# Selective scan and mixture of experts on one core: silu in pairs on ScalarE for the shared expert

## Chip, core and metric

The kernel runs on one core of a Trainium2 chip. The metric is the time of one execution in device microseconds (us), the median of several runs; lower is better. The core has TensorE (PE, matmuls into PSUM banks), VectorE (DVE), ScalarE (ACT, functions by table), GpSimd (POOL), a queue of SyncE (SP) that issues the DMAs, and 16 DMA engines.

## What is computed

The reference is one layer: a selective scan, a layer norm, a mixture of experts with a shared expert, and a layer norm. Input x has 4 sequences of 512 tokens with 256 channels; the scan has 16 states a channel.

```python
xp = einsum('bld,pd->blp', x, W_x)              # delta_p (64), B (16), C (16)
delta = softplus(einsum('blr,dr->bld', delta_p, W_dt) + b_dt)
A_bar = exp(einsum('bld,dn->bldn', delta, A))   # A = -exp(A_log)
h_t = A_bar_t * h_(t-1) + delta_t * B_t * x_t   # over the 512 tokens
y_t = sum_n h_t * C_t
x = layernorm(x + y + x * D)
# mixture of experts over 2048 tokens
scores = softmax(top_2(x @ router_w))           # 8 experts
routed = sum over the 2 experts of scores * (silu(x @ w1_g) * (x @ w1_u)) @ w2
shared = silu(x @ w_gate) * (x @ w_up) @ w_down # w_gate, w_up: 256 x 1024
out = layernorm(x + routed + shared)
```

The change is in `silu(x @ w_gate) * (x @ w_up)` of the shared expert.

## The kernel before

**The scan.** A partition holds one of 16 states of one of 8 channels, so a sequence has NG = 32 steps n of 128 partitions by 512 tokens. A step has four parts: ScalarE makes the decay exp(A delta) into one of three PSUM banks `da` (L788; it waits for the scan of three steps before, which frees the bank), VectorE runs the recurrence with one scan instruction (L911; it waits for the decay, and for GpSimd's product of four steps before), GpSimd multiplies the state by C (`hc`, L1263), and TensorE sums over the states, four steps at a time (`sum_quad`, L497 to L508; in the loop at every n with n % 4 == 3). Every four steps VectorE also makes the drive delta B x of the next four, one product of 128 x 2048 (`drive`, L894), from rows that SP's queue loads two drives ahead.

**The work beside it.** While sequence b is scanned, what sequence b - 1 still needs runs between the steps: its layer norm (turn0, turn1), its transposes (back0, back1), the router's logits, the choice of experts on VectorE (tokens, first, second, ranks, ex, rows), the scatter of its token rows to the experts' lists on GpSimd (scatter0 to 7), and the shared expert. Tables written by hand say behind which step n an engine does which piece: `TENSOR_AT`, `SCALAR_AT`, `VECTOR_AT`, `POOL_AT` (L73 to L87). Each engine does its pieces in that order and waits for each by semaphores: an engine that waits for a piece also holds the scan's work behind it. For the last sequence the same pieces run behind the scan, in an order given by `AFTER` (L112) for TensorE and by calls of `post(LAST, ...)` for the others.

**The shared expert.** Its 1024 inner channels are cut into NI = 8 pieces. For piece i TensorE fills a bank with g_i = x @ w_gate and one with u_i = x @ w_up, six matmuls of 512 columns each (L558; weights and x are split into a high and a low part). Since silu(g) = 0.5 g (1 + tanh(g / 2)), ScalarE makes tanh(g / 2) into `th` (two places, L753), and VectorE makes two products: "u" (L993) act = (th + 1) u, and "v" (L999) act = 0.5 g act. Exp and tanh need no table load between them. Then `down0` and `down1` multiply act by w_down in pieces (L569).

**The banks.** Beside the scan there are three working banks, and `BANK` (L64) gives each piece its bank; `count_uses` (L120) numbers the uses of each bank in TensorE's order. `fill` waits until the use before has been drained, `filled` waits for the matmuls, `drained_by` marks a bank as read. g's bank is drained by v, u's by u. Behind the scan seven banks are taken in rotation.

**Behind the scan** come the last sequence's pieces, then 39 blocks of 128 tokens through the experts (up L639, silu L847, product L1141, down L658), added into the output rows by GpSimd's indirect DMAs, and the last layer norm.

Of the kernel before, what the change touches and what calls it, by code (L numbers as in the profile page):

```python
# [65 lines left out]
BANK |= {"logits": 1, "C": 2} | {f"g{i}": 2 - i % 2 for i in range(NI)} | {f"u{i}": 0 for i in range(NI)}  # L66
# [11 lines left out]
SCALAR_AT = {3: ["dp"], 4: ["z0"], 5: ["z1"], 6: ["soft"], 7: ["log"], 9: ["turn0", "turn1"], 11: ["back0", "back1"],  # L78
             14: ["logits"], 15: ["g0"], 16: ["twin"], 17: ["g1"], 19: ["g2"], 20: ["ex"], 21: ["g3"], 23: ["g4"],
             25: ["g5"], 27: ["g6"], 29: ["g7"], 31: ["C"]}  # L80
VECTOR_AT = {5: ["turn0", "turn1"], 9: ["down0"], 11: ["back0", "back1"], 14: ["down1"], 15: ["tokens", "first"],
             16: ["u0", "second"], 17: ["v0"], 18: ["u1"], 19: ["v1"], 20: ["u2", "ranks"], 21: ["ex", "rows", "v2"],
             22: ["u3"], 23: ["v3"], 24: ["u4"], 25: ["v4"], 26: ["u5"], 27: ["v5"], 28: ["u6"], 29: ["v6"],
             30: ["u7"], 31: ["v7"]}
# [35 lines left out]
def count_uses():  # L120

    held, uses = [0] * NWORK, {}

    def use(m, name, k):
        held[k] += 1
        uses[m, name] = (k, held[k])

    for name in PREP + FIRST_QUAD:
        if name in BANK:
            use(0, name, BANK[name])  # L130
    for b in range(NB):
        for n in range(NG):
            for m, name in side_steps((TENSOR_0, TENSOR_AT), b, n):
                name, _, piece = name.partition(".")
                if piece in ("", "0") and name in BANK:
                    use(m, name, BANK[name])
    k = 1
    for m, name in AFTER:
        name, _, piece = name.partition(".")
        if name != "quad" and piece in ("", "0"):  # L140
            use(m, name, k)
            k = (k + 1) % NWORK
    return uses, held
# [15 lines left out]
def program(nc, A, out):  # L159
# [10 lines left out]
    with ExitStack() as ctx:  # L170
# [186 lines left out]
        th_ready = sem("th_ready")  # L357
# [93 lines left out]
        def _(pe):  # L451
# [58 lines left out]
            def post(m, name):  # L510
# [50 lines left out]
                else:  # L561
# [4 lines left out]
                    for k in range(piece % 2 * NI // 2, (piece % 2 + 1) * NI // 2):  # L566
                        if i == 0 and t == 0:
                            drain_of(pe, m, f"g{k}")
# [117 lines left out]
        def _(se):  # L686
# [30 lines left out]
            def post(m, name):  # L717
# [28 lines left out]
                else:  # L746
# [6 lines left out]
                    act_(th[:, i % 2, :], w[:, :], ACT.Tanh, scale=0.5).then_inc(th_ready, 1)  # L753
# [70 lines left out]
            for name in ("g0", "ex", "g1", "twin"):  # L824
                post(LAST, name)
# [56 lines left out]
        def _(ve_):  # L882
# [32 lines left out]
            def post(m, name):  # L915
# [73 lines left out]
                elif name[0] == "u":  # L989
                    i = int(name[1:])  # L990
                    ve_.wait_ge(th_ready, NI * m + i + 1)
                    w = filled(ve_, m, name)
                    drained_by(nc.vector.scalar_tensor_tensor(out=act[:, i, :], in0=th[:, i % 2, :], scalar=1.0,  # L993
                                                              in1=w[:, :], op0=ALU.add, op1=ALU.mult), m, name)
                elif name[0] == "v":
                    i = int(name[1:])
                    drain_of(ve_, m, f"u{i}")
                    w = filled(ve_, m, f"g{i}")
                    drained_by(nc.vector.scalar_tensor_tensor(out=act[:, i, :], in0=w[:, :], scalar=0.5,  # L999
                                                              in1=act[:, i, :], op0=ALU.mult, op1=ALU.mult),  # L1000
                               m, f"g{i}")
# [64 lines left out]
            for name in ("tokens", "first", "second", "u0", "ex", "ranks", "rows"):  # L1066
                post(LAST, name)
            for name in ("v0", "u1", "v1"):
                post(LAST, name)
# [43 lines left out]
            for i in range(2, NI):  # L1113
                post(LAST, f"u{i}")
                post(LAST, f"v{i}")
# [438 lines left out]
```

## Time and profile before

| | |
|---|---|
| time, median of 3 runs | 612.68 us (610.47 to 614.22) |
| the profiled execution | 609.64 us, with a span of 607.8 us from first to last instruction |
| TensorE busy | 476.8 us (78%) |
| VectorE busy | 420.1 us (69%) |
| GpSimd busy | 295.7 us (49%) |
| ScalarE busy | 236.9 us (39%) |
| scans L911 | 128 x 1210 ns |
| drives L894 | 31 x 2275 ns |
| decays L788 | 120 x 689 ns |
| u L993, v L999 | 32 x 667 ns, 32 x 671 ns |
| tanh L753 | 32 x 595 ns |
| ACT_TABLE_LOAD | 10 in all, 1283 ns each |

The page gives the busy time of each engine, the span in 40 equal slices with the busy share in tenths, the chain of work that ended last, and the costliest groups of instructions with what ended the idle time ahead of them. The scan runs from about 23 us to 326 us, the last sequence's pieces to about 379 us, the experts to about 568 us. The times in all views count from the start of the span. A row of a timeline is: start in us, duration in us, engine, line, operation, what it writes and reads, and in square brackets the idle time ahead of it and what ended it. The durations of neighbours overlap a little; the pitch of starts is what one costs in a row.

### The profile page before, as it was taken

The page shows a single profiled execution, that of the slowest core. Times are in us where ns is not written, and L with a number is a line of the kernel's source. Part 1 is how long each engine was busy: PE and PEld are TensorE (multiplying, and loading weights), DVE is VectorE, ACT ScalarE, POOL GpSimd, SP SyncE. Part 2 cuts the span into 40 slices and gives each one's busy share as a digit, 9 for nine tenths or more (in the row PEclk, how much of TensorE's full clock was granted, in tenths as well). Part 3 has the DMA queues.
Part 4 walks back from the last instruction along what each step waited for, and adds up shares of the span by engine and source line. Part 5 has one row for each costly group of instructions (what it writes and reads, how often), then busy time and mean ns, then how long its engine had stood idle before and what let it go on. Part 6 is the DMA issues. An engine that isn't in the chain of part 4 may idle for free.

```text
span 607.8 us, 8014 instructions
## 1 busy us (share of the span) xinstructions
PE 476.8 (78%) x1950; PEld 316.4 (52%) x1950; DVE 420.1 (69%) x571; ACT 236.9 (39%) x402; POOL 295.7 (49%) x258
## 2 busy tenths in 40 slices
PE   6882547758878678777788999799999999999600
PEld 1320002425445444554546688588888888888500
DVE  0699879998999989999897688554443443444135
ACT  3548537623375434353342433423222222222104
POOL 0266979934979439774484050033333333333414
PEclk9995566787999879798799999999999999999855
DMA  8799999997999969999927855477677777776394
GB/s 317 241 285 282 292 299 274 274 310 190 273 250 277 275 160 273 262 250 293 307 77 273 331 140 172 134 164 166 163 174 160 168 167 155 162 161 162 60 285 138
DMA packets 96507, 133.70 MB, mean 220 GB/s; under 512 B 13632, under 2 KB 53696, under 8 KB 95168
## 3 DMA queue, kind: packets, MB, share of 16 engines
q1 hardware_dynamic: 89312, 123.84, 72.7%
q0 software_dynamic: 7152, 9.34, 8.6%
q8 instruction: 19, 0.31, 0.2%
q14 instruction: 24, 0.20, 0.1%
HBM read 105.47 MB, written 31.24 MB: 225 GB/s over the span
## 4 chain that ended last, share of the span: by engine, by line
PE 35%; DMA 5%; POOL 5%; issue 3%; DVE 3%; ACT 1%; POOLq 0%; DVEq 0%; SPq 0%; ACTq 0%
PE bank L639 15%; PE bank L658 10%; PE bank L558 4%; PE bank L569 3%; POOL hc L1263 2%; DMA act_quarters<-ab 2%; DMA abp<-act_quarters 1%; PE bank L622 1%; POOL slots L1248 1%; DMA fin<-acc_rows 1%; DMA acc_rows<-ob,lst 1%; POOL fin_rs L1200 1%; DVE aT L1151 1%; PE bank L506 0%; ACT w L816 0%
## 5 line engine op out<-in xcount | busy, mean ns | idle before, releaser
L1263 POOL TENSOR_TENSOR hc<-h,cc 128x512 f32<-128x512 f32 x128 | 161.2, 1277 | 102.8 <-DVE h L911 76.0
L911 DVE TENSOR_TENSOR_SCAN h<-bank,wide_dx 128x512 f32<-128x512 f32 x128 | 151.0, 1210 | 7.1 <-ACT bank L788 3.9
L639 PE MATMUL bank<-w,xbT 128*128 x468 | 117.7, 400 | 1.7 <-DVE ab L1141 1.0
L788 ACT ACTIVATE bank<-wide_delta,aneg 128x512 f32<-128x512 f32 x120 | 80.5, 689 | 46.0 <-DVE h L911 44.5
L639 PEld LDWEIGHTS bank<-w,xbT 128*128 128x128 f32 x468 | 85.2, 188 | 19.5 <-issue 2.6
L1151 DVE STREAM_TRANSPOSE aT<-abp 128x512 f32<-128x512 f32 x38 | 41.8, 1099 | 63.9 <-DMA abp<-act_quarters 60.8
L658 PE MATMUL bank<-w,aT 128*128 x312 | 75.9, 387 | 4.0 <-DVE aT L1151 3.9
L1286 POOL DMA_INDIRECT acc_rows<-ob,lst x20 | 31.2, 1560 | 95.6 <-ACT ob L856 92.1
L894 DVE TENSOR_TENSOR wide_dx<-wide_dx,bank 128x2048 f32<-128x2048 f32 x31 | 70.5, 2275 | 6.9 <-DMA wide_dx<-delta_rows 6.5
L658 PEld LDWEIGHTS bank<-w,aT 128*128 128x128 f32 x312 | 59.6, 193 | 15.9 <-issue 6.7
L558 PE MATMUL bank<-xhi,wg_hi 128*128 128x512 f32 x128 | 48.9, 466 | 22.2 <-DVE act L993 15.5
L569 PE MATMUL bank<-wd,act 128*128 128x256 f32 x256 | 60.9, 392 | 1.8 <-DVE act L993 1.8
L1286 POOL DMA_INDIRECT odd_rows<-ob,lst x19 | 29.7, 1562 | 60.7 <-ACT ob L856 60.7
L856 ACT ACTIVATE ob<-bank,lst 128x256 f32<-128x256 f32 x39 | 18.5, 475 | 102.9 <-PE bank L658 102.9
L569 PEld LDWEIGHTS bank<-wd,act 128*128 128x128 f32 x256 | 49.1, 196 | 13.9 <-DVE act L993 3.7
L1141 DVE TENSOR_TENSOR ab<-bank,sg 128x512 f32<-128x512 f32 x38 | 26.2, 690 | 38.0 <-ACT sg L847 21.8
L506 PE MATMUL bank<-hc,pack 128*32 128x512 f32 x256 | 44.3, 771 | 9.3 <-POOL hc L1263 9.2
L753 ACT ACTIVATE th<-bank 128x512 f32<-128x512 f32 x32 | 19.0, 595 | 79.9 <-PE bank L558 75.2
L558 PEld LDWEIGHTS bank<-xhi,wg_hi 128*128 128x128 f32 x128 | 23.1, 208 | 47.0 <-DVE act L993 26.7
L558 PE MATMUL bank<-xlo,wg_hi 128*128 128x512 f32 x128 | 43.7, 425 | 0.0
L558 PE MATMUL bank<-xhi,wg_lo 128*128 128x512 f32 x128 | 43.6, 424 | 0.0
L1248 POOL DMA_INDIRECT slots<-xe,pos x32 | 32.5, 1014 | 9.5 <-issue 6.4
(146 smaller groups left out, 528.0 us busy)
## 6 DMA issues: line engine op xcount, KB each, us to landing
wide_dx<-delta_rows SPq DMA_DIRECT2D x124, 256.0 KB, 6.0
wide_delta<-delta_rows SPq DMA_DIRECT2D x120, 256.0 KB, 7.0
act_quarters<-ab SPq DMA_DIRECT2D x38, 256.0 KB, 3.1
abp<-act_quarters SPq DMA_DIRECT2D x38, 256.0 KB, 3.0
w<-in_w SPq DMA_DIRECT2D x6, 1024.0 KB, 8.5
xb<-slots SPq DMA_DIRECT2D x39, 128.0 KB, 2.3
w_raw<-in_w SPq DMA_DIRECT2D x8, 512.0 KB, 4.9
odd_rows<-in_empty SPq DMA_DIRECT2D x1, 2176.0 KB, 18.5
```

The source lines that it names most:

```text
L506: mm = nc.tensor.matmul(yp[32 * q:32 * q + 32, :], col("ysel")[:, (k % 4) * 32:(k % 4) * 32 + 32], hc[:, (4 * k + q) % 8, :], start=False, ...
L558: mm = nc.tensor.matmul(w[:, :], a[:, side, k, i * P:(i + 1) * P], x[:, k, :], start=(t == 0), stop=(t == len(terms) - 1))
L569: mm = nc.tensor.matmul(w[:, t * D:(t + 1) * D], act[:, k, (2 * i + t) * P:(2 * i + t + 1) * P], wd[:, k, :], start=(k == 0), stop=(k == N ...
L639: mm = nc.tensor.matmul(dst[i % 2][:, :], xbT[:, i % 2, x, k, :], w1_flat[:, ds(base + ((w * DT + k) * 2 + half) * INTER, INTER)], start=( ...
L658: mm = nc.tensor.matmul(out_p[i % 2][:, 0:D], aT[:, i % 2, k * P:(k + 1) * P], w2_flat[:, ds(base + k * D, D)], start=(k == 0), stop=(k == ...
L788: act_(decay, delta, ACT.Exp, scale=aneg[:, n:n + 1]).then_inc(decay_ready, 1)
L894: tt(out=at_[:, :, :], in0=at_[:, :, :], in1=wide_b, op=ALU.mult).then_inc(bx_ready, 8 if k == 1 else 4)
L911: nc.vector.tensor_tensor_scan(out=h[:, n % 4, :], data0=da[(NG * b + n) % 3][:, :], data1=wide[1][(NG * b + n) // 4 % RING][:, n % 4, :], ...
L1151: nc.vector.transpose(aT[:, i % 2, :].rearrange("p (k t c) -> p c k t", c=4, t=QU), abp[:, i % 2, :, :].rearrange("p c (k t) -> p c k t", ...
L1248: po.indirect_dma_start(out=slot_d, in_=xe[:, k, t, :], in_offset=None, out_offset=bass.IndirectOffsetOnAxis(ap=pos[:, m, k, t:t + 1], axis=0)
L1263: po.tensor_tensor(out=hc[:, n % 8, :], in0=h[:, n % 4, :], in1=cc[:, b % 2, :], op=ALU.mult).then_inc(hc_ready, 1)
L1286: po.indirect_dma_start(out=(acc_d, odd_d)[i % 2], in_=ob[:, i % 2, :], in_offset=None, compute_op=ALU.add, out_offset=bass.IndirectOffset ...
```

## The change

ScalarE makes silu(g) itself into `th`, and drains g's bank by that; VectorE has one product a piece, act = th u. Silu and exp are in different tables (in the profile a load stands ahead of the first silu of L847). The gates are taken in pairs: in `SCALAR_AT` "g0, g1" stand behind step 16, "g2, g3" behind 21, "g4, g5" behind 25 and "g6, g7" behind 29, so that there is one load ahead of a pair and one behind it. "twin" goes ahead of the first pair. TensorE fills both gates of a pair ahead of its two u, and "ranks" comes ahead of g2; B, C and down0.0 move by one or two steps. VectorE's u moves to steps 17, 18, 22, 24, 26, 27, 30 and 31, and its "ranks" from step 20 to 18. The three banks rotate by pairs (`PAIR_BANKS`): g2 takes the bank that ranks had before it, u1 that of g0, u3 that of g2, u5 that of g4, u7 that of g6. Behind the scan ScalarE does "ex" ahead of g0, so that one load leads into silu's table, and the experts' silu finds it there.

```diff
--- before.py
+++ after.py
@@ -63,7 +63,11 @@
 
 BANK = {"down0": 0, "dp": 1, "z0": 2, "z1": 1, "down1": 0, "turn0": 2, "turn1": 1, "back0": 1, "back1": 2,
         "logits": 0, "C": 1, "x0": 0, "x1": 2, "x2": 0, "x3": 2, "tokens": 1, "ranks": 0}
-BANK |= {"logits": 1, "C": 2} | {f"g{i}": 2 - i % 2 for i in range(NI)} | {f"u{i}": 0 for i in range(NI)}
+
+PAIR_BANKS = [(2, 0, 1), (0, 1, 2), (1, 2, 0), (2, 0, 1)]
+BANK |= {"logits": 1, "C": 0}
+BANK |= {f"g{2 * j + i}": PAIR_BANKS[j][i] for j in range(NI // 2) for i in range(2)}
+BANK |= {f"u{2 * j + i}": PAIR_BANKS[j][2 - 2 * i] for j in range(NI // 2) for i in range(2)}
 NWORK = 7
 NRAW = 4
 
@@ -72,16 +76,15 @@
 LATE = ["down0.1", "down0.2", "down0.3", "down0", "down1"] + [f"down1.{k}" for k in range(4)]
 TENSOR_AT = {0: ["dp"], 1: ["z0"], 2: ["z1"], 4: ["turn0", "turn1"], 5: ["down0.1", "down0.2"], 6: ["down0.3"],
              9: ["back0", "back1"], 10: ["down1.0", "down1.1"], 11: ["down1.2"], 12: ["logits", "down1.3", "g0"],
-             13: ["tokens", "u0"], 14: ["g1"], 15: ["u1"], 16: ["g2"], 17: ["u2"], 18: ["ranks", "g3"],
-             19: ["u3"], 20: ["g4"], 21: ["u4"], 22: ["g5"], 23: ["u5"], 24: ["g6"], 25: ["u6"], 26: ["g7"],
-             27: ["u7"], 28: ["C"], 29: ["B"], 30: ["down0.0"]}
+             13: ["tokens"], 14: ["g1"], 15: ["u0"], 16: ["u1"], 17: ["ranks"], 18: ["g2"], 19: ["g3"], 20: ["u2"],
+             22: ["u3"], 23: ["g4"], 24: ["g5"], 25: ["u4"], 26: ["u5"], 27: ["g6"], 28: ["g7"], 29: ["u6", "B"],
+             30: ["u7", "C"], 31: ["down0.0"]}
 SCALAR_AT = {3: ["dp"], 4: ["z0"], 5: ["z1"], 6: ["soft"], 7: ["log"], 9: ["turn0", "turn1"], 11: ["back0", "back1"],
-             14: ["logits"], 15: ["g0"], 16: ["twin"], 17: ["g1"], 19: ["g2"], 20: ["ex"], 21: ["g3"], 23: ["g4"],
-             25: ["g5"], 27: ["g6"], 29: ["g7"], 31: ["C"]}
+             14: ["logits"], 15: ["twin"], 16: ["g0", "g1"], 18: ["ex"], 21: ["g2", "g3"], 25: ["g4", "g5"],
+             29: ["g6", "g7"], 31: ["C"]}
 VECTOR_AT = {5: ["turn0", "turn1"], 9: ["down0"], 11: ["back0", "back1"], 14: ["down1"], 15: ["tokens", "first"],
-             16: ["u0", "second"], 17: ["v0"], 18: ["u1"], 19: ["v1"], 20: ["u2", "ranks"], 21: ["ex", "rows", "v2"],
-             22: ["u3"], 23: ["v3"], 24: ["u4"], 25: ["v4"], 26: ["u5"], 27: ["v5"], 28: ["u6"], 29: ["v6"],
-             30: ["u7"], 31: ["v7"]}
+             16: ["second"], 17: ["u0"], 18: ["ranks", "u1"], 21: ["ex", "rows"], 22: ["u2"], 24: ["u3"], 26: ["u4"],
+             27: ["u5"], 30: ["u6"], 31: ["u7"]}
 POOL_AT = {6: ["rstd"], 9: ["delta"], 11: ["dx"], 18: ["tok"], 22: ["score", "rows", "scatter0"],
            23: ["scatter1"], 24: ["scatter2"], 25: ["scatter3"], 26: ["scatter4"], 27: ["scatter5"], 28: ["scatter6"],
            29: ["scatter7"]}
@@ -127,7 +130,7 @@
 
     for name in PREP + FIRST_QUAD:
         if name in BANK:
-            use(0, name, BANK[name])
+            use(0, name, 2 if name == "C" else BANK[name])
     for b in range(NB):
         for n in range(NG):
             for m, name in side_steps((TENSOR_0, TENSOR_AT), b, n):
@@ -354,7 +357,6 @@
         scattered = sem("scattered")
 
 
-        th_ready = sem("th_ready")
         sums_out = sem("sums_out")
         info_ready = sem("info_ready")
         pads_ready = sem("pads_ready")
@@ -565,7 +567,7 @@
                     t = piece // 2
                     for k in range(piece % 2 * NI // 2, (piece % 2 + 1) * NI // 2):
                         if i == 0 and t == 0:
-                            drain_of(pe, m, f"g{k}")
+                            drain_of(pe, m, f"u{k}")
                         mm = nc.tensor.matmul(w[:, t * D:(t + 1) * D],
                                               act[:, k, (2 * i + t) * P:(2 * i + t + 1) * P], wd[:, k, :],
                                               start=(k == 0), stop=(k == NI - 1))
@@ -750,7 +752,7 @@
                         drain_of(se, m, f"u{i - 2}")
                     elif m > 0:
                         drain_of(se, m - 1, f"u{i + NI - 2}")
-                    act_(th[:, i % 2, :], w[:, :], ACT.Tanh, scale=0.5).then_inc(th_ready, 1)
+                    drained_by(act_(th[:, i % 2, :], w[:, :], ACT.Silu), m, name)
 
             def take_y(b, dt):
                 se.wait_ge(y_quads, NQ * b + 4 * dt + 4)
@@ -821,7 +823,7 @@
             for name in ("turn0", "turn1", "back0", "back1", "logits"):
                 post(LAST, name)
             split(4)
-            for name in ("g0", "ex", "g1", "twin"):
+            for name in ("ex", "g0", "g1", "twin"):
                 post(LAST, name)
             for j in range(5, E):
                 split(j)
@@ -988,17 +990,9 @@
                                             op=ALU.add).then_inc(posf_ready, 1)
                 elif name[0] == "u":
                     i = int(name[1:])
-                    ve_.wait_ge(th_ready, NI * m + i + 1)
+                    drain_of(ve_, m, f"g{i}")
                     w = filled(ve_, m, name)
-                    drained_by(nc.vector.scalar_tensor_tensor(out=act[:, i, :], in0=th[:, i % 2, :], scalar=1.0,
-                                                              in1=w[:, :], op0=ALU.add, op1=ALU.mult), m, name)
-                elif name[0] == "v":
-                    i = int(name[1:])
-                    drain_of(ve_, m, f"u{i}")
-                    w = filled(ve_, m, f"g{i}")
-                    drained_by(nc.vector.scalar_tensor_tensor(out=act[:, i, :], in0=w[:, :], scalar=0.5,
-                                                              in1=act[:, i, :], op0=ALU.mult, op1=ALU.mult),
-                               m, f"g{i}")
+                    drained_by(tt(out=act[:, i, :], in0=th[:, i % 2, :], in1=w[:, :], op=ALU.mult), m, name)
                 else:
                     i = int(name[4])
                     in_place = m >= REST
@@ -1063,9 +1057,7 @@
             for name in ("back0", "back1"):
                 post(LAST, name)
             post(REST, "down1")
-            for name in ("tokens", "first", "second", "u0", "ex", "ranks", "rows"):
-                post(LAST, name)
-            for name in ("v0", "u1", "v1"):
+            for name in ("tokens", "first", "second", "ex", "u0", "ranks", "rows", "u1"):
                 post(LAST, name)
 
 
@@ -1112,7 +1104,6 @@
             nc.vector.tensor_scalar_add(info[:, 1, :], btc[:, 7, :], float(E * REGION)).then_inc(info_ready, 1)
             for i in range(2, NI):
                 post(LAST, f"u{i}")
-                post(LAST, f"v{i}")
             for j in range(4, 12):
                 split(j)
             post(LAST, "down0")
```

## Rows read from the trace of the kernel before

**Rows 1.** Stretches: length, busy us (instructions) of PE, PEld, DVE, ACT, POOL, PEclk, DMA, GB/s
```profile
122.45:165.62 43.17, 32.43 (x124) 18.41 (x117) 40.10 (x52) 14.69 (x26) 25.52 (x24) 0.88 0.91 255
200.57:243.90 43.33, 32.87 (x125) 18.68 (x125) 40.09 (x52) 15.59 (x27) 25.67 (x25) 0.88 0.89 231
278.68:325.77 47.09, 35.57 (x140) 20.76 (x138) 43.21 (x53) 17.28 (x27) 29.06 (x27) 0.86 0.71 221
216.20:221.90 5.70, 5.70 (x18) 2.84 (x19) 4.45 (x12) 2.39 (x4) 0.71 (x1) 0.50 0.17 48
225.46:243.90 18.44, 16.25 (x66) 8.90 (x65) 18.26 (x19) 8.45 (x15) 16.33 (x15) 1.00 0.99 266
249.90:257.00 7.10, 7.04 (x23) 6.05 (x24) 6.98 (x10) 2.77 (x5) 5.23 (x5) 0.57 0.98 246
```

**Rows 2.** Groups by line and form: count, busy us, mean ns, idle before
```profile
L1141 DVE TENSOR_TENSOR ab<-bank,sg 128x512 f32<-128x512 f32 x38 | 26.2, 690 | 38.0 <-ACT sg L847 21.8 <-PE bank L639 12.8 <-issue 3.0
L847 ACT ACTIVATE sg<-bank 128x512 f32<-128x512 f32 x39 | 23.3, 598 | 34.2 <-PE bank L639 34.2
...
L999 DVE SCALAR_TENSOR_TENSOR act<-bank,act 128x512 f32<-128x512 f32 x32 | 21.5, 671 | 0.2
```

**Rows 3.** Timeline of ScalarE, exp to ln and back in sequence 2
```profile
178.48 1.28 ACT L710 ACT_TABLE_LOAD   x1
179.78 1.06 ACT L710 ACTIVATE lnt<-lnt 128x1024 f32<-128x1024 f32 x1
180.85 1.28 ACT L788 ACT_TABLE_LOAD   x1
```

**Rows 4.** Timeline of VectorE, second half of sequence 2, and experts' start
```profile
202.95 1.22 DVE L911 TENSOR_TENSOR_SCAN h<-bank,wide_dx 128x512 f32<-128x512 f32 x1
204.09 0.66 DVE L993 SCALAR_TENSOR_TENSOR act<-th,bank 128x512 f32<-128x512 f32 x1
...
204.88 0.81 DVE L954 TENSOR_TENSOR eq<-lg,mx 128x32 f32<-128x32 f32 x1
...
206.70 1.22 DVE L911 TENSOR_TENSOR_SCAN h<-bank,wide_dx 128x512 f32<-128x512 f32 x1
...
216.41 0.75 DVE L977 TENSOR_TENSOR offs<-offs,bank 128x8 f32<-128x8 f32 x4 [0.40 <-PE bank L549]
...
217.42 1.22 DVE L911 TENSOR_TENSOR_SCAN h<-bank,wide_dx 128x512 f32<-128x512 f32 x1
...
220.37 1.22 DVE L911 TENSOR_TENSOR_SCAN h<-bank,wide_dx 128x512 f32<-128x512 f32 x1 [0.49 <-ACT bank L788]
223.13 0.69 DVE L993 SCALAR_TENSOR_TENSOR act<-th,bank 128x512 f32<-128x512 f32 x1 [1.55 <-PE bank L558]
...
380.68 4.63 DVE L1053 TENSOR_TENSOR w<-w_raw,w 128x1024 fp32r<-128x1024 f32 x4 [0.49 <-ACT w L816]
```

**Rows 5.** Timeline of TensorE, around 216 us and behind the scan
```profile
216.21 1.20 PE L558 MATMUL bank<-xhi,wg_hi 128*128 128x512 f32 x2
...
219.05 1.94 PE L506 MATMUL bank<-hc,pack 128*32 128x512 f32 x8
220.91 1.19 PE L558 MATMUL bank<-xhi,wg_hi 128*128 128x512 f32 x2
...
349.37 0.73 PE L558 MATMUL bank<-xhi,wg_hi 128*128 128x512 f32 x2 [0.68 <-DVE act L999]
```

**Rows 6.** Timeline of GpSimd, second half of sequence 2
```profile
204.38 1.27 POOL L1263 TENSOR_TENSOR hc<-h,cc 128x512 f32<-128x512 f32 x1 [4.85 <-DVE h L911]
...
221.19 3.79 POOL L1263 TENSOR_TENSOR hc<-h,cc 128x512 f32<-128x512 f32 x3 [8.36 <-PE bank L506]
...
227.35 1.29 POOL L1263 TENSOR_TENSOR hc<-h,cc 128x512 f32<-128x512 f32 x1
...
229.85 1.30 POOL L1263 TENSOR_TENSOR hc<-h,cc 128x512 f32<-128x512 f32 x1
```

**Rows 7.** Chain of work that ended last, behind the scan: start, us, what
```profile
349.37 15.66 PE bank L558 x66
```

## The prediction

> **What bounds the kernel now.** I read the page first (VectorE is at 9 tenths in nearly every slice of the scan, ScalarE far below), then stretches by steps of the scan, then the timelines of VectorE, TensorE, ScalarE and GpSimd in one second half of a sequence, and last the chain of waits. Each sequence has 32 scan steps. The change works in the second halves (from the drive of step 16 to the next sequence's drive) of sequences 1, 2 and 3, and in the part behind the scan. Those halves take 43.17 and 43.33 us, and the last one, up to GpSimd's last product, 47.09 us [rows 1]. In the first two VectorE is busy for 40.1 us and ScalarE for 15 [rows 1]: VectorE sets the pace, and what it loses counts. What idles it there is step 22 above all: 0.49 us for ScalarE's decay and 1.55 us for the matmuls of u3 [rows 4]. The last half is different at its end: there GpSimd, which alternates a product hc with a scatter, is the last to be done. Behind the scan TensorE sets the time, with 66 gate matmuls in one run of 15.66 us [rows 7].
>
> **What the change removes.** Eight "v" products a sequence. One takes 671 ns [rows 2]; the instruction behind such a product starts 0.58 us after it. Eight are 4.64 us a sequence, on the engine that sets the pace. The "u" product has v's form now (671 ns) and becomes one product of th and a bank; the nearest row of that form, L1141, is 690 ns [rows 2]. That is 0.02 us each at most, taken as nothing. Silu takes 598 ns [rows 2], no more than tanh did (595 ns in the table of the profile), so the function itself costs nothing.
>
> **What it adds: two table loads a pair.** The trace has the same kind of switch for ln: a load of 1.28 us, the ln 1.30 us behind the load's start, and the load back 0.01 us behind the ln's end [rows 3]. So a switch is 1.30 us, and a pair stands on ScalarE for 1.30 + 0.5 + 0.6 + 1.30 = 3.7 us between two decays. Decay n+1 stands behind it, and VectorE's scan n+1 waits for that. The cover: with three decay banks ScalarE can be three steps ahead, and any four steps in a row hold one drive (from 200.57, where the half starts, to 202.95: 2.38 us) and scans of 1.14 us [rows 1, 4]. That is 3 x 1.14 + 2.38 = 5.8 us, against 3.7 and two decays of 0.7: 5.1. A pair whose banks are full when ScalarE comes to it is hidden; one that ScalarE has to wait for is not, and then the switch back shows too.
>
> **Pair by pair, on the times of sequence 2.** *Pair 0* (behind decay 16): its cover is longer still, as VectorE does "second" between scans 16 and 17. Hidden. One thing is not gained here: eq of "second" took 0.81 us and ended at 205.69, when GpSimd's product ended (204.38 + 1.27) [rows 4, 6]; I read it as held by that product. Without u0 ahead of it, it is held as long, so scan 17 stays at 206.70, and u0 now comes behind it (+0.58).
>
> *Pair 1* (behind decay 21) is the tight one. g2 takes the bank of "ranks" now, so its matmuls wait until VectorE has read the ranks: 206.70 + 1.14 + 0.58 (u0) + 1.14 (scan 18) + 1.0 (ranks, from 216.41 to 217.42) [rows 4] = 210.6. TensorE has nothing but "ranks" to do between u1 and that, a wait like that ahead of the row at 216.21, behind which it ran at a granted clock of 0.50 (the 1.2 GHz level) for 5.7 us [rows 1]: 2.84 us for a gate (216.21 to 219.05) and 1.86 for the quad (219.05 to 220.91) [rows 5]. The same again gives g2 at 213.45 and the quad at 215.3; g3 begins slow and ends fast, 1.95 us by estimate from a gate of 2.84 and one of 1.42 (6 x 15.66 / 66, rows 7): 217.25. ScalarE: silu to 217.9, load to 219.2, decay 22 to 219.9. VectorE: u1 to 211.1, scan 19 to 212.25, drive 20 to 214.6, scans 20 and 21 to 216.9, scores and rows to 217.6 (218.5 if "rows" is held by a product). Scan 22 waits until 219.95: a stall of 2.3 us, in place of 0.49 + 1.55. In the old timeline it starts at 220.37.
>
> *Pair 2:* u2 behind scan 22, scan 23, drive 24, scan 24, u3 and scan 25 end at 228.1. TensorE does u2 and u3 to 220.1, waits for ScalarE's copy of y behind decay 23 (219.9 + 0.65 + 0.55 = 221.1), does the quad and its diagonal (2 us) and g4 and g5 (1.42 each, at the 1.00 clock of the stretch from 225.46 [rows 1]): 226.0. Silu, load, decay 26: 228.6, a stall of 0.5 us. *Pair 3:* u4 (its bank is read at 226.95) to 228.4, u5 229.8, quad 230.9, g6 and g7 to 233.8; decay 30 is ready at 236.4 and scan 30 due at 236.7. Hidden. u7 ends at 240.15, so the half takes 240.15 - 200.57 = 39.6 us.
>
> **The sum.** Sequence 1: 43.17 - 39.6 = 3.6 us. Sequence 2: 43.33 - 39.6 = 3.75. Sequence 3 ends through GpSimd: hc of step 22 ends at 222.4 instead of 221.19 + 3.79 = 224.98 [rows 6]; from there it goes product, scatter at 2.50 us a step (227.35 to 229.85) [rows 6] whatever VectorE does, so the gain is 2.6, not 3.7. Behind the scan TensorE waited 0.68 us at 349.37 for v0 [rows 5], for the bank of g0; now silu frees that bank, behind "ex" and one load, and I take the 0.7 as gained (bounds: nothing, and 0.7). The load ahead of the experts' first silu goes away, but VectorE splits weights from 380.68 to 385.31 [rows 4] and takes that silu only then: nothing; without that cover 1.3. The other matmuls stay. Total: 3.6 + 3.75 + 2.6 + 0.7 = 10.65 us. The profiled execution becomes 609.64 - 10.65 = 599.0. It lies 3.0 us below the median of the runs shown, 612.68, so of the runs I expect 612.68 - 10.65 = 602.0 us. One per cent, about what a measurement of this kernel can tell from no change, is 6.1 us.
>
> **Bounds.** For pair 1: at 1.00 throughout, g3 ends at 214.5 and decay 22 at 217.1, and scan 22 follows VectorE at 217.6 to 218.5: 1.5 to 2.3 us better a half, and pair 2 loses its 0.5, some 2.5 x 3 = 7.5 us: 594.5. If g3 is slow to its end (2.84), 0.9 worse a half: 604.7. Whether the load into silu's table waits for the bank or runs ahead of it moves pair 2 alone, by 0.35 a half. The first halves keep their order; GpSimd comes into them 3.7 - 2.6 = 1.1 us later against VectorE, which needs its product of four steps before, and none is taken as waited for.
>
> **Rivals.** *TensorE stays slow (slower than before).* Place: u2 to g5. The gates come in bursts behind waits now, and in the 7.1 us from 249.90 the clock was 0.57 [rows 1] though TensorE was busy for 7.04 of it. At 1.2 GHz a gate costs 2.84 instead of 1.42. If that holds to g5, g3 ends at 218.2, u3 at 223.9, quad 4 at 227.6, g5 at 233.3 and decay 26 at 235.9 instead of 228.6: 7.3 us a half, 3.6 worse than before, 3 x 3.6 - 0.7 = 10 us: 623. It decides from about three slow gates beyond g3 on (3 x 1.42 is a half's gain). Against it: 1.00 from 225.46 to 243.90 [rows 1] with 16.25 of 18.44 us busy.
>
> *The switch costs more than its row.* At twice 1.30, pairs 1 and 2 come 1.3 us later each and pair 3 up to 1.0; in the last half only pair 1 counts. Some 3 of the 10.65 us remain: 609.5, no difference to tell. For it speaks only that ln's switches are the only ones amid decays; against it, that these show no gap [rows 3]. The Trainium skill (ScalarE: Activation LUTs, What ACT_TABLE_LOAD costs) states 1283 ns for the load and some 1380 ns of drain, 2.66 us for a switch, by which the time would be that of this rival, and its section on table sets asks for all work of one set before a switch, which this change breaks 24 times in the scan. The trace agrees with the 1283 ns and shows no drain.
>
> *The transfers become the bound.* The DMA engines are busy for 0.89 of sequence 2's half [rows 1]; 0.89 x 43.33 = 38.6 us is just under the new 39.6, so a little more work or a queue in the wrong order shows. With a loss of 5 us or more in all: 607 to 612, no difference. Against it: the half moved 231 GB/s, and its end from 225.46 on 266 [rows 1].
>
> *The covers hold everywhere* (TensorE fast at pair 1): 594.5.
>
> **How the numbers follow.** Forecast 0.58; covers hold 0.08; dearer switch 0.08; transfers 0.11; TensorE slow 0.15. Faster by over 1%: 0.58 + 0.08 = 0.66. Within 1%: 0.08 + 0.11 = 0.19. Slower: 0.15. The range leaves out the slow case and little else: 594 to 612; the forecast's own is 597 to 606.
>
> **What would show it.** 24 more loads of 1.28 us in the scan, each ACTIVATE within 0.05 us behind its load; second halves of 39 to 40 us; VectorE's waits for decay 22 and 26, about 2.3 and 0.5 us; g2 right behind the ranks at a granted clock of 0.5; GpSimd's last product 10 us earlier; no wait of TensorE at g0's bank behind the scan. It is wrong if scan 17 or 30 waits for a decay by more than 1 us, if the first halves grow, if a switch takes over 1.4 us, or if u2 to g5 run at 0.5.

## The result

The changed kernel takes 608.69 us (median of 20 runs, 602.48 to 614.17) where the kernel before takes 613.36 us (20 runs beside them, 606.22 to 618.0). The ratio is 0.9923, with a 95% interval of 0.9896 to 0.9951: a gain of 0.77%, some 4.7 us, in place of the 10.65 us forecast. By the bound of 1% this is "within 1%". The time lies inside the range, 6.7 us above the predicted one. Ratios and intervals are taken over each kernel's faster executions, those within 1.5% of its fastest; the profiled ones of e6 and e7 are not among them, so no cause below rests on their lengths.

Two lines of the page of the changed kernel. VectorE's busy time fell by 14.9 us and ScalarE's rose by 32.3 us, as 32 products went and 24 loads came. The scans' wait for ScalarE's decays rose all the same, from 3.9 to 10.5 us.

```profile
PE 477.6 (79%) x1950; PEld 317.7 (52%) x1950; DVE 405.2 (67%) x539; ACT 269.2 (44%) x426; POOL 295.9 (49%) x258
L913 DVE TENSOR_TENSOR_SCAN h<-bank,wide_dx 128x512 f32<-128x512 f32 x128 | 150.2, 1210 | 14.0 <-ACT bank L790 10.5
```

Stretches of the changed kernel, in the columns of [rows 1]: the three second halves, then three stretches of TensorE outside them.

```profile
119.13:158.84 39.71, 28.28 (x116) 16.39 (x117) 36.92 (x44) 22.64 (x32) 25.25 (x24) 0.87 0.99 271
195.93:236.41 40.48, 31.01 (x125) 18.00 (x124) 36.93 (x45) 24.40 (x34) 25.42 (x24) 0.87 0.88 227
274.14:318.54 44.40, 32.79 (x136) 20.37 (x135) 40.02 (x45) 27.42 (x35) 29.09 (x27) 0.87 0.77 235
163.80:167.80 4.00, 3.93 (x11) 0.79 (x11) 4.00 (x3) 0.53 (x1) 3.95 (x4) 0.50 1.06 310
256.60:262.50 5.90, 5.85 (x18) 5.07 (x19) 5.90 (x7) 4.09 (x7) 4.12 (x4) 0.50 1.07 267
318.50:325.80 7.30, 7.21 (x25) 4.57 (x26) 2.27 (x2) 0.60 (x1) 0.04 (x1) 0.62 0.85 295
```

The halves took 3.46, 2.85 and 2.69 us less than in [rows 1], where 3.6, 3.75 and 2.6 were forecast. The last three rows are the news: there TensorE is at 1.2 GHz (0.50), or partly so (0.62). The stretches of the kernel before that begin with the same matmuls ran at full clock:

```profile
170.60:173.70 3.10, 3.05 (x12) 0.75 (x12) 3.10 (x3) 1.40 (x3) 3.10 (x4) 1.00 0.85 204
264.00:270.00 6.00, 5.87 (x34) 4.34 (x35) 6.00 (x7) 3.98 (x7) 4.22 (x4) 1.00 1.07 250
325.70:331.00 5.30, 5.23 (x31) 3.93 (x32) 2.28 (x3) 0.75 (x2) 0.02 (x1) 1.00 0.78 283
```

TensorE's timeline of the changed kernel at these places, with the end of g2's wait for "ranks" first:

```profile
205.68 1.22 PE L560 MATMUL bank<-xhi,wg_hi 128*128 128x512 f32 x2 [3.48 <-DVE rk L980]
...
163.87 2.04 PE L483 MATMUL bank<-dps,pack 64*128 64x512 f32 x2 [2.27 <-ACT dps L694]
165.84 1.93 PE L508 MATMUL bank<-hc,pack 128*32 128x512 f32 x8
...
251.03 1.06 PE L508 MATMUL bank<-hc,pack 128*32 128x512 f32 x8
256.65 1.94 PE L529 MATMUL bank<-pack,xe 128*128 128x128 f32 x8 [4.56 <-ACT xe L727]
258.39 5.73 PE L571 MATMUL bank<-wd,act 128*128 128x256 f32 x16
...
318.59 1.94 PE L508 MATMUL bank<-hc,pack 128*32 128x512 f32 x8 [3.10 <-POOL hc L1254]
320.46 5.50 PE L571 MATMUL bank<-wd,act 128*128 128x256 f32 x16
```

And of the kernel before:

```profile
170.65 1.09 PE L481 MATMUL bank<-dps,pack 64*128 64x512 f32 x2 [1.53 <-ACT dps L692]
...
264.13 1.06 PE L527 MATMUL bank<-pack,xe 128*128 128x128 f32 x8 [3.06 <-ACT xe L725]
265.03 3.62 PE L569 MATMUL bank<-wd,act 128*128 128x256 f32 x16
...
325.77 1.07 PE L506 MATMUL bank<-hc,pack 128*32 128x512 f32 x8
326.77 3.72 PE L569 MATMUL bank<-wd,act 128*128 128x256 f32 x16
```

z0 is released 5.03 us behind the drive that starts the first half in both kernels (163.87 - 158.84, 170.65 - 165.62). back0 is released at 20.24 and 20.23 us (from 236.41 and 243.90). Only TensorE comes there earlier. So its gap is longer (2.27 us for 1.53, 4.56 for 3.06), and behind it the same matmuls take nearly twice as long. The last quad is alike: TensorE has nothing left that its order puts ahead of the quad, waits 3.10 us for GpSimd, and the quad and the 16 matmuls behind it cost 0.87 + 1.78 = 2.65 us more. VectorE's timeline shows who pays in the first halves; the rows from 212.62 to 224.95, of a second half, are read further down:

```profile
170.21 1.22 DVE L913 TENSOR_TENSOR_SCAN h<-bank,wide_dx 128x512 f32<-128x512 f32 x1 [0.95 <-ACT bank L790]
...
192.83 1.10 DVE L956 TENSOR_TENSOR eq<-lg,mx 128x32 f32<-128x32 f32 x1
193.97 1.20 DVE L958 TENSOR_TENSOR key<-eq,pack 128x32 f32<-128x32 f32 x1
...
212.62 1.19 DVE L985 TENSOR_TENSOR pr<-oh,rk 128x64 f32<-128x64 f32 x1
215.21 1.22 DVE L913 TENSOR_TENSOR_SCAN h<-bank,wide_dx 128x512 f32<-128x512 f32 x1 [1.15 <-ACT bank L790]
...
224.95 1.22 DVE L913 TENSOR_TENSOR_SCAN h<-bank,wide_dx 128x512 f32<-128x512 f32 x1 [1.60 <-ACT bank L790]
...
269.80 0.69 DVE L1007 TENSOR_TENSOR sums<-bank,xe 128x512 f32<-128x512 f32 x1 [3.42 <-PE bank L571]
```

The row at 269.80 waited 0.46 us before (274.32). The waits at 215.21 and 224.95 are those of scans 22 and 26.

**The balance.** e1 and e2 below are one more profile of each kernel; "first half" is from the drive of step 0 to that of step 16.

| stage, us | before, e1 | after, e2 | mean change |
|---|---|---|---|
| second half of sequence 1 | 43.17, 43.35 | 39.71, 40.54 | -3.1 |
| second half of sequence 2 | 43.33, 43.44 | 40.48, 39.31 | -3.5 |
| second half of sequence 3, to GpSimd's last product | 47.04, 46.30 | 44.40, 44.39 | -2.3 |
| first half of sequence 2 | 34.95, 34.97 | 37.09, 37.19 | +2.2 |
| first half of sequence 3 | 34.78, 37.58 | 37.73, 36.49 | +0.9 |
| from GpSimd's last product to the last sequence's gates | 15.12, 15.12 | 17.77, 17.76 | +2.65 |
| these gates to the experts' first product | 44.60, 44.60 | 43.45, 43.44 | -1.15 |

That is 10.05 us gained and 5.75 given back, -4.3 in all, beside the -4.7 of the medians. The 0.9 of sequence 3 is less than the two profiles of one kernel differ there, so it is not shown to come from the change. What is left out scatters: the way to step 16 of sequence 1 is between 118.15 and 126.97 us in the profiles of this study, mostly by the pitch of sequence 0's steps, and the experts, from their first product to the end, take 221.56 to 226.44 (e4 aside, 215.33). The changed kernel's two profiles are the longest there, 226.44 and 224.27 against 222.36 and 222.49 before; the kernels made from it, with the same code there, take 221.56 to 223.87, so this is counted as scatter, which two profiles can't prove. By what is left out the two profiled spans of each kernel have the same mean, 606.9 us (607.8 and 606.0; 606.2 and 607.6), so only the medians tell the kernels apart.

### The profile page after: what moved, and what is told of

Same layout as the page of the kernel before. It is cut to its first block and busy times, and to the rows that moved or that the text cites. A ratio compares the mean times of both kernels' runs of the same rounds, so it can differ in the third digit from the quotient of the medians.

```text
span 606.2 us, 7971 instructions
## 1 busy us (share of the span) xinstructions
PE 477.6 (79%) x1950; PEld 317.7 (52%) x1950; DVE 405.2 (67%) x539; ACT 269.2 (44%) x426; POOL 295.9 (49%) x258
## 5 line engine op out<-in xcount | busy, mean ns | idle before, releaser
L913 DVE TENSOR_TENSOR_SCAN h<-bank,wide_dx 128x512 f32<-128x512 f32 x128 | 150.2, 1210 | 14.0 <-ACT bank L790 10.5
L641 PEld LDWEIGHTS bank<-w,xbT 128*128 128x128 f32 x468 | 85.2, 188 | 19.4 <-issue 2.6
L571 PE MATMUL bank<-wd,act 128*128 128x256 f32 x256 | 64.1, 407 | 0.2 <-DVE act L995 0.2
L571 PEld LDWEIGHTS bank<-wd,act 128*128 128x128 f32 x256 | 51.6, 207 | 14.2 <-issue 4.2
L560 PE MATMUL bank<-xhi,wg_hi 128*128 128x512 f32 x128 | 45.6, 438 | 14.0 <-DVE rk L980 10.4
L560 PE MATMUL bank<-xlo,wg_hi 128*128 128x512 f32 x128 | 41.7, 408 | 0.0
L560 PE MATMUL bank<-xhi,wg_lo 128*128 128x512 f32 x128 | 41.5, 406 | 0.0
L849 ACT ACTIVATE sg<-bank 128x512 f32<-128x512 f32 x39 | 23.3, 599 | 34.5 <-PE bank L641 34.5
```

The lines of the kernel that those rows point to most:

```text
L560: mm = nc.tensor.matmul(w[:, :], a[:, side, k, i * P:(i + 1) * P], x[:, k, :], start=(t == 0), stop=(t == len(terms) - 1))
L571: mm = nc.tensor.matmul(w[:, t * D:(t + 1) * D], act[:, k, (2 * i + t) * P:(2 * i + t + 1) * P], wd[:, k, :], start=(k == 0), stop=(k == N ...
L641: mm = nc.tensor.matmul(dst[i % 2][:, :], xbT[:, i % 2, x, k, :], w1_flat[:, ds(base + ((w * DT + k) * 2 + half) * INTER, INTER)], start=( ...
L913: nc.vector.tensor_tensor_scan(out=h[:, n % 4, :], data0=da[(NG * b + n) % 3][:, :], data1=wide[1][(NG * b + n) // 4 % RING][:, n % 4, :], ...
```

## The experiments

The theory ("clock" in the expectations): the second halves gained nearly as forecast, and about half of it is given back where TensorE falls to 1.2 GHz behind gaps that grew. The rivals: the table loads cost more than forecast ("load"), the experts' part is longer ("experts"), or new waits for banks cost the time. "Tail" below is the way from GpSimd's last product to the last sequence's gates.

**Both kernels again** (no edit).

> The kernel before once more, for a second profile. If the stages are properties of the program, its second halves are 43.2 to 43.6 us, its first halves 34.8 to 35.5, 15.1 us lie between GpSimd's last product of the scan and the last gates, and the experts take 222 to 223 us; the way to step 16 of sequence 1 varies by several us with the transfers. Ratio 1.00.

> The changed kernel once more, for a second profile. Clock theory: the long first halves (37.1 and 37.7 us) and the 17.8 us behind the scan come from TensorE's lower clock behind gaps that the program makes, so at least the 17.8 comes again, and back0 of sequence 3 is slow again if its gap is as long. Experts theory: 226 us again. Chance of one run: 222 to 223 us for the experts, as in all kernels of the first job.

607.77 and 609.43 us, one run each. What is constant over the two profiles of a kernel is in the table. The first half of sequence 3 is not: in e1 the kernel before has the slow back0 too, and VectorE waits 3.25 us at its sums:

```profile
247.72 5.86 PE L569 MATMUL bank<-wd,act 128*128 128x256 f32 x24
...
260.15 1.94 PE L527 MATMUL bank<-pack,xe 128*128 128x128 f32 x8 [4.72 <-ACT xe L725]
```

In the first profile of before the 24 down matmuls ahead of it took 7.50 us, for 5.86 here, at the lower clock (0.57, [rows 1]), and so the gap was only 3.06: there a slow stretch made the next gap shorter. So the kernel before has this loss too, and the 0.9 us between the means is not told from scatter. In e2 the gap ahead of back0 is 3.50 us; back0 itself ran at full clock (1.07 us), and the 16 downs behind it took 5.31.

**Keep TensorE busy in the gaps** (e3): matmuls of a zero block, added to a bank, so that nothing changes in what is computed; one ahead of z0 (`m >= 2`), three ahead of each back0 beside the scan, two ahead of the last quad.

```diff
+            def idle_work(count):
+                for _ in range(count):
+                    nc.tensor.matmul(yp[0:64, :], ident[0:64, 64:128], xT[0:64, 0, 0:L], start=False, stop=False)
```

> The changed kernel with TensorE kept busy in three gaps by matmuls that add zero to the bank of y: one ahead of z0, three ahead of back0 (sequences 1 to 3), two ahead of the last quad. Clock theory: what the second halves gain is given back because TensorE runs dry in these gaps and works at 1.2 GHz behind them. Then the first half of sequence 2 falls from 37.1 to about 36 us and that of sequence 3 from 37.7 to about 35, the way from GpSimd's last product of the scan to the last gates from 17.8 to about 15.3, the second halves stay at 39.7 to 40.5, and the time is 6 us under the changed kernel: ratio to the kernel before about 0.982. Load theory: the missing time is that of the 24 table loads; the zero matmuls change nothing, 0.992. Experts theory: the experts' part is 4 us longer in the changed kernel; nothing changes but the three places, and it stays at 226 us from the first product to the end.

604.78 us, ratio 0.9901 (0.9855 to 0.9947). All three places go back to full clock: the way from the drive of step 4 to that of step 8, behind z0, from 10.07 to 8.69 us, the first half of sequence 3 from 37.73 to 34.81, the tail from 17.77 to 15.14. But in sequence 2 back0 has hardly a gap, and there the three matmuls hold it up; VectorE waits twice, and this half stays at 37.23 us:

```profile
188.59 1.29 DVE L952 TENSOR_TENSOR xlo<-bank,xhi 128x512 fp32r<-128x512 f32 x2 [0.98 <-ACT xhi L750]
...
197.42 0.69 DVE L1016 TENSOR_TENSOR sums<-bank,xe 128x512 f32<-128x512 f32 x1 [1.80 <-PE bank L579]
```

So in this kernel each place is fast again with its gap filled, and the time alone would not have shown it: 0.982 was expected.

**The same matmuls in the kernel before** (e5).

> The kernel before with the same zero matmuls in the same three places. Clock theory: it had no slow z0 in sequence 2, a fast back0 and no gap at the last quad, so it gains nothing to 1 us: ratio 0.998 to 1.003. If zero matmuls help for another reason, it gains as much as the changed kernel does from them: 0.990. Experts theory: its experts' part stays at 222 us, against 226 in all kernels made from the changed one.

614.57 us, ratio 1.0072 (1.0037 to 1.0106): slower, and by more than expected. Without a gap they only stand in the way. GpSimd's last product ends at 327.10, but the quad starts behind the zero matmuls, and the tail is 16.80 us in place of 15.12:

```profile
326.96 1.93 PE L468 MATMUL bank<-xT,pack 64*64 64x512 f32 x4
328.82 1.07 PE L512 MATMUL bank<-hc,pack 128*32 128x512 f32 x8
```

So e3's effect is not a gift of the zero matmuls to any kernel; it belongs to the gaps of the changed kernel.

**Zero matmuls ahead of ranks (three) and g2 (two) as well** (e6, e3's edit and these).

> As the changed kernel with the zero matmuls in the three gaps, and three more ahead of ranks and two ahead of g2. Clock theory: g2, the quad and g3 run at 2.4 GHz, decay 22 is ready some 2.5 us earlier, and scan 22 waits for ScalarE no longer; the second halves fall from 39.7 to 40.5 to some 38.5, GpSimd's scatters start 1.2 us earlier, and the ratio is about 0.977. Load theory: 0.992, as the loads are all there.

601.85 us, ratio 0.9834 (0.9776 to 0.9892). The interval overlaps e3's, so the share of the two new places stays open.

**Only where the gap grew** (e9): one zero matmul ahead of z0, three ahead of back0 in sequence 3 alone, and behind the scan a piece of real work in the gap ahead of the last quad.

```diff
+                        if m >= 2:
+                            idle_work(1)
...
+                        if m == REST:
+                            idle_work(3)
...
-AFTER = ([(REST, "down0.1"), (LAST, "quad"), (REST, "down0.2"), (REST, "down0.3"),
+AFTER = ([(REST, "down0.1"), (REST, "down0.2"), (LAST, "quad"), (REST, "down0.3"),
```

> The changed kernel with zero matmuls only where a gap was seen: one ahead of z0 (sequences 2 and 3), three ahead of back0 in sequence 3 alone; and behind the scan down0.2 moved ahead of the last quad, real work in the gap of 3.1 us. Clock theory: first halves of 35 to 35.7 and 34.8 us, 13.3 to 15.1 us behind the scan, second halves as in the changed kernel: 7 to 8 us under it, ratio 0.980 to 0.985. If the clock was not the cause, the first halves stay at 37 us and the ratio at 0.992.

597.88 us, ratio 0.9827 (0.9771 to 0.9883), an interval clear of the changed kernel's. TensorE at the three places:

```profile
171.48 1.12 PE L489 MATMUL bank<-dps,pack 64*128 64x512 f32 x2 [1.17 <-ACT dps L702]
...
262.02 1.07 PE L537 MATMUL bank<-pack,xe 128*128 128x128 f32 x8 [0.71 <-ACT xe L735]
262.93 3.62 PE L579 MATMUL bank<-wd,act 128*128 128x256 f32 x16
...
320.37 1.07 PE L514 MATMUL bank<-hc,pack 128*32 128x512 f32 x8 [1.41 <-POOL hc L1262]
```

First halves of 35.71 and 34.80 us, tail 13.39 (1.7 us below that of before, as a down moved into the gap). The second halves, 39.65 and 39.52, are like those of the changed kernel. So in this profile the three places have back what was lost there, but for 0.75 us in the first half of sequence 2 (35.71 - 34.96), without touching what the change gains; the tail's 1.7 us are a gain of the moved down, beyond that.

**No table load** (e4): tanh in place of silu, in the table that exp uses. The outputs are then not the reference's.

```diff
-                    drained_by(act_(th[:, i % 2, :], w[:, :], ACT.Silu), m, name)
+                    drained_by(act_(th[:, i % 2, :], w[:, :], ACT.Tanh), m, name)
```

> The changed kernel with tanh in the place of silu in the shared expert (a part that is computed otherwise, so the outputs are not the reference's): no load ahead of or behind a pair in the scan, all else as changed. Load theory: the whole missing 6 us and the stalls at scans 22 and 26 go: halves of 37 us, first halves of 35, ratio 0.975 or less. Clock theory: the stalls at scans 22 and 26 shrink by about 1.3 and 1.6 us, halves of 37 to 38.5, but the first halves stay long (37 or more) and some of it is given back there: ratio 0.982 to 0.990.

600.63 us, ratio 0.9855 (0.9808 to 0.9901). The halves are 37.83 and 37.80 us, 2.2 below the mean of the four of the changed kernel: that is what 8 loads of 1.28 us leave uncovered. The tail is 17.96 us, as slow as with the loads, so the loads don't make the gap there. The first halves are another matter. By the clock theory they were to stay at 37 us or more; they are 35.45 and 34.81 us, without a zero matmul:

```profile
166.42 1.09 PE L483 MATMUL bank<-dps,pack 64*128 64x512 f32 x2 [0.97 <-ACT dps L694]
...
254.89 1.07 PE L529 MATMUL bank<-pack,xe 128*128 128x128 f32 x8 [2.20 <-ACT xe L727]
```

z0 is released 5.04 us behind the drive here too, but TensorE waits 0.97 us for it and not 2.27, and runs at full clock. So in sequence 2, by this profile, the loads have a second price: their stalls hold VectorE, and with it the drive and z0's release, back against TensorE, and the gap at z0 is longer for it. Each theory missed here, the load rival on the total (0.975 or less), the clock theory on the first halves.

**u3 one step earlier** (e10), so that ScalarE's second silu of pair 2 finds its place in `th` free sooner.

```diff
-             22: ["u2"], 24: ["u3"], 26: ["u4"]
+             22: ["u2"], 23: ["u3"], 26: ["u4"]
```

> The changed kernel with one edit: VectorE's u3 behind scan 23 instead of 24. The stall of scan 26 is 1.60 us in every half of the changed kernel. If it comes from the two places of th (silu of g5 waits until u3 has read its place), it falls to about 0.7 us, as g5's matmuls then end last, and the second halves of sequences 1 and 2 get 0.9 us shorter each. If it comes from the loads alone, 1.60 stays. Total: 2 us, ratio 0.989.

Scan 26 now waits 0.86 us in all three halves, not 1.60:

```profile
229.03 1.22 DVE L913 TENSOR_TENSOR_SCAN h<-bank,wide_dx 128x512 f32<-128x512 f32 x1 [0.86 <-ACT bank L790]
```

The cause of that wait is shown. The halves are 39.94 and 39.64 us none the less, since pair 1's wait came out at 1.38 and 1.05; 604.3 us, ratio 0.9908 (0.9868 to 0.9948), is no different from the changed kernel's. The first half of sequence 2 is 35.79 us here, without a zero matmul.

**g2 in u0's bank** (e7), so that g2 need not wait until VectorE has read the ranks.

```diff
-PAIR_BANKS = [(2, 0, 1), (0, 1, 2), (1, 2, 0), (2, 0, 1)]
+PAIR_BANKS = [(2, 0, 1), (1, 0, 2), (0, 2, 1), (2, 1, 0)]
```

> The changed kernel with one edit: the banks of pair 1 swapped (g2 in the bank of u0, g3 in that of ranks; pairs 2 and 3 follow). If scan 22 waits because g2's matmuls wait for the ranks to be read, g2 starts about 2 us earlier, decay 22 is ready before VectorE has done the rows, and the stall of scan 22 (1.2 to 1.4 us in the changed kernel) goes: the quad of steps 20 to 23 takes 9.4 us in all three halves instead of 9.5 to 10.9. If it comes from the table load alone, it stays. The long first halves and the 17.8 us behind the scan stay. Total: 2 to 3 us, ratio 0.988.

599.38 us, ratio 0.9688 (0.9619 to 0.9758; of the medians alone, 599.38 / 612.17 = 0.979). g2 is held by u0's product now, for 1.48 us, and scan 22 follows VectorE without a wait, as it does in e13, so that wait came from g2's bank:

```profile
207.95 1.22 PE L560 MATMUL bank<-xhi,wg_hi 128*128 128x512 f32 x2 [1.48 <-DVE act L995]
...
218.22 1.21 DVE L913 TENSOR_TENSOR_SCAN h<-bank,wide_dx 128x512 f32<-128x512 f32 x1
```

The long first halves and the tail were expected to stay. In its one profile they did not (34.94, 36.12 and 15.12 us); why, no run shows.

**Combinations**: e9 and e10 (e12), e9 and e7 (e13), all three (e11).

> As the last, without the swapped banks. The stall of scan 22 stays at about 1 us, that of scan 26 at 0.9: second halves of 39 to 39.5 us, ratio 0.980 to 0.983.

> The changed kernel with the swapped banks of pair 1 and the three gaps filled (zero matmuls ahead of z0 and, in sequence 3, back0; down0.2 ahead of the last quad), u3 where the change put it. Clock theory: second halves of 39.6 us as with the swapped banks alone, first halves of 35 and 34.8, 13.4 us behind the scan, 597 us or less, ratio 0.968 to 0.976: the fastest of all. If what a second half gains always comes back in the next first half, it is no faster than the swapped banks alone.

> The changed kernel with all that helped: zero matmuls ahead of z0 and, in sequence 3, back0; down0.2 ahead of the last quad; u3 behind scan 23; the banks of pair 1 swapped. Clock theory and the two stalls together: second halves of 38 to 39 us, first halves of 35 to 35.7 and 34.8, 13.4 us behind the scan: 2 to 4 us under the kernel with the gaps alone (0.983), so 0.976 to 0.980. If the gaps come back at other places with the new timing, a first half is at 37 us again and the ratio at 0.983 or more.

| | us | ratio (95%) | second halves 1, 2 | first halves 2, 3 | tail |
|---|---|---|---|---|---|
| e12 | 599.74 | 0.9781 (0.9727 to 0.9835) | 39.36, 38.68 | 37.18, 34.80 | 15.04 |
| e13 | 597.02 | 0.9821 (0.9763 to 0.9879) | 39.75, 39.80 | 35.69, 36.45 | 13.80 |
| e11 | 598.45 | 0.9756 (0.9704 to 0.9808) | 37.52, 37.51 | 37.47, 36.23 | 15.10 |

They do not add up. In e11 pairs 1 and 2 are nearly covered, 2.5 us a half better than the changed kernel, and the first halves are long again. In e12 z0 has the same zero matmul and the same gap as in e9, and the quad behind it runs at the lower clock all the same (0.51 from 171.00 to 175.00; 1.00 in e9 from 171.40 to 177.00):

```profile
169.98 1.12 PE L489 MATMUL bank<-dps,pack 64*128 64x512 f32 x2 [1.17 <-ACT dps L702]
171.03 1.94 PE L514 MATMUL bank<-hc,pack 128*32 128x512 f32 x8
```

In e13 the wait of scan 22 is gone, scan 30 waits 0.4 us in its place, the second halves are no shorter than e9's, and back0 of sequence 3 has a gap again in spite of its zero matmuls, at the lower clock:

```profile
261.33 1.78 PE L537 MATMUL bank<-pack,xe 128*128 128x128 f32 x8 [3.33 <-ACT xe L735]
...
162.18 1.22 DVE L921 TENSOR_TENSOR_SCAN h<-bank,wide_dx 128x512 f32<-128x512 f32 x1 [0.43 <-ACT bank L798]
```

Each new timing moves the gaps, so cover placed for one timing can miss in the next, and e12 shows that cover alone does not hold the clock. The five kernels e7, e9, e11, e12 and e13 beat both kernels, at 597.0 to 599.7 us; as their medians lie within 3 us and e7's interval differs from its median by a per cent, I don't rank them.

## Why the prediction was right and wrong

**Right: the price of a switch.** ScalarE's timeline of pair 0, then of pairs 1 and 2, answers to [rows 3]:

```profile
193.04 1.28 ACT L755 ACT_TABLE_LOAD   x1
194.34 1.09 ACT L755 ACTIVATE th<-bank 128x512 f32<-128x512 f32 x2
195.44 1.28 ACT L790 ACT_TABLE_LOAD   x1
...
205.56 1.28 ACT L755 ACT_TABLE_LOAD   x1
208.65 0.60 ACT L755 ACTIVATE th<-bank 128x512 f32<-128x512 f32 x1 [1.80 <-PE bank L560]
...
222.31 0.60 ACT L755 ACTIVATE th<-bank 128x512 f32<-128x512 f32 x1 [1.54 <-DVE act L995]
222.93 1.28 ACT L790 ACT_TABLE_LOAD   x1
```

194.34 - 193.04 = 1.30 us, and the load back starts 0.01 us behind the second silu. The load into silu's table also runs ahead of the wait for the bank (205.56), so a late bank hides that load. The Trainium skill (ScalarE: Activation LUTs, What ACT_TABLE_LOAD costs) puts a drain of about 1.38 us beside the load of 1283 ns; the load agrees, and no row here shows the drain. The measured 608.69 us lies next to the 609.5 of the rival "the switch costs more", and this is still the wrong story: the right time from a mechanism that the rows exclude.

**Right: the halves, pairs 0 and 3, and where pair 1 stalls.** Forecast 39.6 us, measured 39.31 to 40.54. g2 follows the ranks at once and at 1.2 GHz, as said. Scan 22 was due 19.4 us behind the half's start and came at 19.3 (215.21 - 195.93). Its wait is 1.15 us rather than 2.3 (0.38 in sequence 1), since "rows" was held by GpSimd (212.62: 1.19 us) and VectorE was itself later. Pair 3 is hidden. From 211.43 on two gate matmuls take 0.63 us, full clock, so the rival of a TensorE slow at that place falls. The transfers, busy for 0.99 of the first of these halves at 271 GB/s, did not become the bound.

**Mis-sized: pair 2.** "A stall of 0.5 us" is 1.60. I had the banks, but not that `th` has two places: silu of g5 waits until u3 has read its place (222.31, 1.54 us for VectorE), and u3 stands behind scan 24. That is some 1.1 us a half; e10 shows the cause. Scan 26 waits 1.60 us in every half of both profiles. What differs is pair 1: where scan 22 waits 0.38 us or not at all, the half takes 39.71 and 39.31 us; where it waits 1.15 and 1.22, it takes 40.48 and 40.54.

**Right in size:** the last half, 2.6 forecast and 2.3 in the mean. Behind the scan the wait at g0's bank is gone and 1.15 us are gained between the gates' start and the experts' first product, where 0.7 was taken; the gates are one run in the chain of waits, where [rows 7] had the wait ahead of them:

```profile
342.67 16.89 PE bank L560 x72
```

**Wrong: "The first halves keep their order ... none is taken as waited for", and "The other matmuls stay."** This step failed, and the 5.75 us given back stand against it; growing first halves were one of the prediction's own signs of being wrong. I priced each part as if TensorE's matmuls outside the second halves were fixed blocks. They are not: behind z0, back0 and the last quad the same matmuls took nearly twice as long, at a granted clock of 0.50 (0.62 over the last of the three stretches). The change brings TensorE to z0 and to the last quad earlier, against their release by ScalarE and GpSimd, and it waits longer there. I had the number: GpSimd 1.1 us later against VectorE and TensorE. I asked only whether VectorE would wait for it.

How far the cause is shown differs by place.

- The last quad, 2.65 us: shown. With gaps of 3.00 to 3.12 us (both profiles of the changed kernel, and e4) the tail takes 17.76 to 17.96 us; with 1.22 us behind zero matmuls (e3) it takes 15.14, and with 0.59 or none (the kernel before) 15.12. e10, with 4.72 us and the quad at 1.57, lies between, at 16.76.
- z0, 1.38 us in the first profile (8.69 to 10.07) and 0.58 in e2: that the lower clock costs this is shown, and e3 and e9 win it back by a zero matmul, e4 by leaving the loads out. What makes the clock fall is not the gap's length alone: 2.26 us in e10 cost nothing here (8.69), and 1.17 us in e12, zero matmul and all, cost 0.36 (9.05).
- The rest of sequence 2's first half has another cause in the same shift: 0.74 at "first", from eq's start to the drive (2.36 us from 198.21 before, 3.10 from 192.83). There "key" (193.97) took 1.20 us, held by a product of GpSimd, and 0.20 before (199.61). That is what e9 leaves. In e2 this is 0.96, and 0.68 more go where VectorE waits for TensorE at its sums.
- back0 of sequence 3, 0.9 in the mean: the loss at the lower clock is in the rows, but the kernel before has it too in e1, so that it comes from the change is not shown.

**Open:** what, beside the gaps, decides whether the clock falls; why the combinations do not add; and the scatter of the first 125 us and of the experts' part.

## What to carry to other kernels

When a change shifts the engines against each other, price the gaps that it leaves on TensorE: look at what TensorE waits for next, whether that release moves as well, and what follows it if it runs at half the clock. A gap is a good place for real work that has no other due time (e9's down). A few zero matmuls helped where there was none (e3, e9), but not in every timing (e11, e12, e13), and where there was no gap they cost time (e5). When a total agrees with a rival's number, check the rival's mechanism in the rows before believing it.

## What the runs showed of the hardware

The length of a gap alone does not tell the level behind it. Full clock followed gaps of 3.06 us (back0 before) and 2.20 us (e4's back0 in sequence 3, 1.07 us for the row); half clock followed 4.56 and 4.72 us, but also 1.99 us in e11 (1.94 us for the same row). After 2.26 us in e10 z0 took 1.09 us, and z1 right behind the quad 2.07. After 1.17 us, behind a zero matmul, z0 took 1.12 us in e9 and e12 alike, but the quad behind it 1.06 us in e9 and 1.94 in e12.

A small VectorE product with both inputs in SBUF (128x32) took 0.20 us (199.61 in the kernel before), or ended when a running product of GpSimd did. In the changed kernel GpSimd's four products run from 190.11 to 195.12; eq ended at 193.93 and key at 195.17, one product after the other. The Trainium skill (SBUF — State Buffer, SBUF: two separate sides) says that VectorE and GpSimd share a pair of ports, which the one that starts first holds for its whole instruction, where VectorE's has two SBUF inputs and GpSimd's reads SBUF; these rows agree.
